# Transposing the rows of a four-layer graph network on VectorE instead of TensorE

## The chip, the cores and the metric

The kernel runs on one core of one Trainium2 chip. The metric is the device time in microseconds (us) of one execution. Three runs of the kernel before gave 2605.30 to 2605.36 us, median 2605.34.

## The reference

The input x holds 64 graphs of 128 nodes with 384 features, adj the 64 adjacency matrices (128x128). Four layers follow one another, each as x = layernorm(x + layer(x, adj)):

```
L0 attention, 12 heads of 32:  q,k,v = x@Wq+bq, x@Wk+bk, x@Wv+bv
   s = q.k/sqrt(32) + beta*adj;  s = -9e15 where adj <= 0;  out = softmax(s) @ v
L1 two graph convolutions:     u = h h^T / sqrt(384);  delta = softmax(u)*adj
   attn = delta / (sum(delta)+1e-10)
   ctx = upper(attn)@(h Wl^T+bl) + diag(attn)*(h Ws^T+bs) + lower(attn)@(h Wr^T+br)
   h = relu(layernorm(ctx)*g + beta)
L2 attention, 12 heads:        s = q.k*384**-0.5 + 2*adj;  out = (softmax(s) @ v) @ Wo^T + bo
   (rows whose scores are all zero give zero)
L3 one more convolution as in L1
```

## The kernel before

The work is five phases: p=0 attention of L0 (with a mask), p=1 and p=2 the two convolutions of L1, p=3 attention of L2 (without a mask), p=4 the convolution of L3. Phases 2 and 4 add a residual and normalise; phase 1 does not. Between phases the rows lie in DRAM (`between_0` to `between_3`). Each phase walks over 32 pairs of graphs. Two graphs make 256 rows, so transposed rows of a pair are 128 partitions x 3 blocks of features x 256 columns, 768 floats per partition.

The projections are made in the form fp32r with a high and a low part of both operands: hi*hi + hi*lo + lo*hi, so three matmuls for each block (`xT_hi`, `xT_lo`, `w_hi`, `w_lo`). Each engine has its program written out by hand as a function `step(i, s)`; engines meet in semaphores alone, and the order of lines in a step is the order of the engine's queue. In step i of an attention phase, TensorE works on the scores, softmax weights and values of pair i, and "opens" pair i+1 (projections q, k, v). In step i of a convolution it does all of pair i.

What brings rows to the projections, before:

- SyncE (`load_x`) loads a pair into `x_in[s]`, 128 partitions of 2 x 384 floats, two pairs ahead, in runs of 1536 bytes.
- TensorE (`transpose_rows`, L391) transposes it with six 128x128 transposes into two banks of PSUM. In an attention step they come at the head (in phase 3 three of them ahead of the first scores, three behind); in a convolution they lie between `context(I, 0)` and `context(I, 1)` at the end of the step. `first_rows` does it for the first pair of the next phase.
- ScalarE rounds the banks to `xT_hi` (`opening_xT`, L731; in convolutions `opening_hT`, L852 and L854, which also copies the rows to `hT`), two instructions of 384 columns each.
- VectorE subtracts to get `xT_lo` (`opening_xT` L1001, `opening_lo` L1345), also two instructions.

`xT_hi` and `xT_lo` have one buffer. In phase 3 (unmasked attention) a step of TensorE is, in order: `weigh_values(I-1, g=1)` (L503), the transposes of graph 0, `scores(g=0)` (L459), transposes of graph 1, `mix_heads(I-1, g=1)` (L519), the q projection (L428), `scores(g=1)`, the k projection, transposes of softmax weights (L485) with the v projections (L444) between them, `weigh_values(g=0)`, transposes of weights for g=1, `mix_heads(g=0)`. VectorE takes the scores out of PSUM (L1045), each after the scores of its graph are done; near the end of a step come the value copies (L1028), `row_mean` (L984), `prepare` (in the first 12 steps: low parts and row means of the next phase's weights), `normalise` (L991, which waits for GpSimd's `y_rstd`, L1438), `residual`. ScalarE's step ends with `copy_probT(I, 1)` (L777). GpSimd's step is `scale_prob(g=0)`, `add_bo` (L1445), `scale_prob(g=1)` (L1462), and `make_rstd` for g=1 of the pair before and for g=0 of this pair.

Of the kernel before, what the change touches and what calls it, by code (L numbers as in the profile page):

```python
# [23 lines left out]
ALU = mybir.AluOpType  # L24
# [11 lines left out]
def build(nc: bass.Bass, t, out: bass.AP):  # L36
# [7 lines left out]
    G2 = 2 * N  # L44
    MASKED = -9000000000000000.0
# [31 lines left out]
    graph_view = lambda a: a.rearrange("(i g) q d -> i g q d", g=2)  # L77
    adj_pairs = t["adj"].rearrange("(i g) q k -> i q g k", g=2)

    ctx = ExitStack()  # L80
    with ctx:
# [21 lines left out]
        x_in = [sb(f"x_in{s}", [128, 2, D]) for s in range(2)]  # L103
# [8 lines left out]
        xT_hi = sb("xT_hi", [128, C, G2], FP32R)  # L112
        xT_lo = sb("xT_lo", [128, C, G2], FP32R)
# [104 lines left out]
        hT_ready, hT_hi_ready, hT_lo_ready = sem("hT_ready"), sem("hT_hi_ready"), sem("hT_lo_ready")  # L218
# [28 lines left out]
        def run_pairs(eng, step, unrolled=2):  # L247
# [5 lines left out]
            with eng.Fori(unrolled // 2, PAIRS // 2 - 1) as half:  # L253
                step(2 * half, 0)
                step(2 * half + 1, 1)
            step(PAIRS - 2, 0)
            step(PAIRS - 1, 1)
# [33 lines left out]

        def is_last(i):
            return isinstance(i, int) and i == PAIRS - 1
# [6 lines left out]
        def _(sp):  # L300
# [13 lines left out]
            def load_x(ph, j, s):  # L314
                J = j + PAIRS * ph["p"]

                hold(sp, rows_transposed, 2 * (J - 1))
# [34 lines left out]
            load_adj(PHASES[0], 1, 1)  # L352
            for ph in PHASES:
# [3 lines left out]
                def step(i, s):  # L357
                    nph, nj = ph, i + 2
                    if isinstance(i, int) and i >= PAIRS - 2:
                        nph, nj = PHASES[ph["p"] + 1] if ph["p"] + 1 < len(PHASES) else None, i + 2 - PAIRS  # L360
                    if nph:
                        load_x(nph, nj, s)
# [11 lines left out]
                run_pairs(sp, step)  # L374
# [7 lines left out]
        def _(pe):  # L382
            def transpose_rows(ph, j, s, banks, frees, graphs=(0, 1)):

                J = j + PAIRS * ph["p"]
                pe.wait_ge(x_loaded[s], slot_count(J, s))
                for g in graphs:
                    for free, count in frees[g]:
                        hold(pe, free, count)
                    for c in range(C):  # L390
                        last = nc.tensor.transpose(banks[g][:, c * 128:(c + 1) * 128],  # L391
                                                   x_in[s][:, g, c * 128:(c + 1) * 128], ident[:, :])
                    last.then_inc(rows_transposed, 1)

            def first_rows(p):

                if p == len(PHASES):
                    return
                ph, before = PHASES[p], PHASES[p - 1] if p else None
                if before is None:  # L400
                    transpose_rows(ph, 0, 0, PROJ_BANKS, [[], []])
                elif before["kind"] == "attention":

                    transpose_rows(ph, 0, 0, RING_BANKS[2:4], [[], []])
                else:
                    pairs = PAIRS * (before["k"] + 1)
                    if ph["kind"] == "gcn":
                        transpose_rows(ph, 0, 0, RING_BANKS[2:4], [[(self_ready, 2 * pairs - 1)], [(sides_ready, 4 * pairs - 1)]])
                    else:
                        transpose_rows(ph, 0, 0, PROJ_BANKS, [[(dT_ready, 2 * pairs - 1)], [(dT_ready, 2 * pairs)]])  # L410

            def attention(ph):
# [3 lines left out]
                xT = {"hi": xT_hi, "lo": xT_lo}  # L416

# [4 lines left out]
                def wide(dst, weight, m, first=False):  # L422

                    steps = [(a, b, c) for c in range(C) for a, b in (("hi", "hi"), ("hi", "lo"), ("lo", "hi"))]
# [7 lines left out]
                def opening_qk(j, weight, in_psum, frees, first=False):  # L432
                    for half, ms in enumerate(((0, 1), (2,))):
                        for free, count in frees[half]:
                            hold(pe, free, count)
                        for n, m in enumerate(ms):
                            last = wide(PROJ_BANKS[half][:, n * G2:(n + 1) * G2], weight, m, first and m == 0)
                        last.then_inc(in_psum, 1)

                def opening_v(J, g):  # L440
# [82 lines left out]
                def step(i, s, main=True):  # L523
# [4 lines left out]
                    rows_free = [[(v_ready, 2 * J - 1)], [(v_ready, 2 * J)]]  # L528
                    if main and ph["masked"]:
                        if opening:  # L530
                            transpose_rows(ph, i + 1, o, PROJ_BANKS, rows_free)
# [5 lines left out]
                    elif main:  # L537
                        if not is_first(i):
                            weigh_values(I - 1, R0 - 2, o, 1)
                        if opening:  # L540
                            transpose_rows(ph, i + 1, o, PROJ_BANKS, rows_free, (0,))
                        scores(I, s, 0, is_first(i))
                        if opening:
                            transpose_rows(ph, i + 1, o, PROJ_BANKS, rows_free, (1,))
                        if not is_first(i):
                            mix_heads(I - 1, 1)
                    if opening:
                        opening_qk(J, 0, q_in_psum, [[(xT_lo_ready, 2 * J + 2), (xT_hi_ready, 2 * J + 2)], []], start)
# [4 lines left out]
                    if opening:  # L553
                        opening_qk(J, 1, k_in_psum, [[(q_ready, 2 * J + 1)], [(q_ready, 2 * J + 2)]])
                    if start:
                        await_weight(2)
                    if ph["masked"]:
                        if main:
                            transpose_prob(I, 0, range(R))
                        if opening:  # L560
                            opening_v(J, 0)
                            opening_v(J, 1)
# [5 lines left out]
                    else:  # L568
                        if main:
                            transpose_prob(I, 0, (0, 1))  # L570
                        if opening:
                            opening_v(J, 0)
                        if main:
                            transpose_prob(I, 0, (2, 3))
                        if opening:
                            opening_v(J, 1)
# [10 lines left out]
                first_rows(ph["p"] + 1)  # L587
                mix_heads(PAIRS * (k + 1) - 1, 1)

            def convolution(ph):  # L590
# [3 lines left out]
                xT = {"hi": xT_hi, "lo": xT_lo}  # L594
# [3 lines left out]
                def products_of_rows(I, g):  # L598
                    n = 2 * I + g
                    pe.wait_ge(hT_ready, n + 1)  # L600
# [6 lines left out]
                def project(I, g, first):  # L607
                    n = 2 * I + g
                    pe.wait_ge(hT_hi_ready, n + 1)
                    pe.wait_ge(hT_lo_ready, n + 1)  # L610
                    frees = {("left", 0): (sides_ready, 4 * I), ("right", 0): (self_ready, 2 * I),
                             ("self", 0): (hT_hi_ready, 2 * I + 1), ("left", 1): (hT_hi_ready, 2 * I + 2),
# [40 lines left out]
                def step(i, s):  # L653
                    I, o = i + PAIRS * k, 1 - s
                    products_of_rows(I, 0)
                    products_of_rows(I, 1)
                    project(I, 0, is_first(i))
                    transpose_delta(I, 0)
                    transpose_delta(I, 1)
                    project(I, 1, False)  # L660
                    context(I, 0, is_first(i))
                    if is_last(i):
                        first_rows(ph["p"] + 1)
                    else:
                        transpose_rows(ph, i + 1, o, RING_BANKS[2:4],
# [900 lines left out]
```

## Time and profile before

| what | before |
|---|---|
| median of three runs | 2605.34 us |
| profiled execution: its time, its span | 2605.74 us, 2604.0 us |
| mean granted clock of TensorE | 0.994 |
| busy: TensorE (PE), VectorE (DVE), ScalarE (ACT), GpSimd (POOL) | 98%, 86%, 67%, 27% |
| DMA: bytes, packets of the queue, share of 16 engines | 210.16 MB, 177904, 26.4% |
| phases from about | 0, 588, 1040, 1488 and 2146 us |

The span runs from the first to the last instruction. "Busy" is the time in which an engine has an instruction under way; instructions of one engine overlap at their ends, so the distance from start to start is shorter than the duration of one. PE busy is modelled and says only that TensorE was seldom left without work.

### The profile page before, as it was taken

To read this page: it belongs to the slowest core of one execution; us is meant where nothing else is said; L and a number is where in the kernel's file an instruction comes from. 1 tells how busy PE (TensorE), PEld (TensorE's weight loads), DVE (VectorE), ACT (ScalarE), POOL (GpSimd) and SP (SyncE) were. 2 spreads that over 40 slices of the span, in tenths; PEclk is the share of its full clock that TensorE was granted. 3 is DMA by queue.
4 is the path that set the end of the run, shared out by engine and by line. 5 is a ranking of instruction groups with operands and counts; after the bars stand their busy time and mean duration, and the time that the engine had idled before them with its cause. 6 is when DMAs were issued, how large, how long until landed. Compare 5 with 4: busy or idle time off the path is not lost.

```text
span 2604.0 us, 73502 instructions
## 1 busy us (share of the span) xinstructions
PE 2556.7 (98%) x21504; PEld 2405.3 (92%) x21504; DVE 2227.8 (86%) x8860; ACT 1736.2 (67%) x6065; POOL 698.4 (27%) x1451
## 2 busy tenths in 40 slices
PE   8999999989999999999999999999999989999998
PEld 7998999979999999999999989999999979999998
DVE  6998888877887877988888889998888888888888
ACT  6888888884554444566565577877777765565655
POOL 0000000001111111333333334443344432333333
PEclk9999999999999999999999999999999999999999
DMA  4222222223222222432332232122212222323322
GB/s 136 66 80 81 74 68 81 78 70 106 65 63 71 64 62 65 136 101 86 96 100 83 88 101 80 61 61 64 78 61 61 66 69 86 101 87 95 100 84 76
DMA packets 178061, 211.72 MB, mean 81 GB/s; under 512 B 13808, under 2 KB 177904, under 8 KB 177904
## 3 DMA queue, kind: packets, MB, share of 16 engines
q1 hardware_dynamic: 177904, 210.16, 26.4%
q14 instruction: 124, 1.02, 0.1%
q8 instruction: 33, 0.54, 0.1%
HBM read 147.20 MB, written 62.91 MB: 81 GB/s over the span
## 4 chain that ended last, share of the span: by engine, by line
PE 96%; DVE 1%; issue 1%; POOL 1%; ACT 1%; DMA 0%; SPq 0%; POOLq 0%; DVEq 0%; ACTq 0%
PE bank L622 34%; PE bank L428 16%; PE bank L444 8%; PE bank L485 7%; PE bank L604 5%; PE bank L391 4%; PE bank L459 4%; PE bank L503 4%; PE bank L519 4%; PE bank L650 4%; PE bank L640 2%; PE bank L641 2%; PE bank L513 1%; PE bank L629 1%; ACT prob L769 0%
## 5 line engine op out<-in xcount | busy, mean ns | idle before, releaser
L769 ACT ACTIVATE prob<-score,neg_max 128x128 f32<-128x128 f32 x1536 | 596.7, 396 | 63.3 <-DVE neg_max L1045 61.9
L622 PE MATMUL bank<-w_hi,xT_hi 128*128 128x384 f32 x1728 | 600.1, 347 | 5.0 <-issue 5.0
L622 PE MATMUL bank<-w_hi,xT_lo 128*128 128x384 f32 x1728 | 583.7, 338 | 0.0
L622 PE MATMUL bank<-w_lo,xT_hi 128*128 128x384 f32 x1728 | 583.4, 338 | 0.0
L428 PE MATMUL bank<-xT_hi,w_hi 128*128 128x256 f32 x1152 | 334.6, 290 | 10.8 <-DVE w_lo L949 6.4
L622 PEld LDWEIGHTS bank<-w_hi,xT_hi 128*128 128x128 f32 x1728 | 325.9, 189 | 5.3 <-issue 5.3
L622 PEld LDWEIGHTS bank<-w_lo,xT_hi 128*128 128x128 f32 x1728 | 326.2, 189 | 0.0
L622 PEld LDWEIGHTS bank<-w_hi,xT_lo 128*128 128x128 f32 x1728 | 325.2, 188 | 0.0
L428 PE MATMUL bank<-xT_hi,w_lo 128*128 128x256 f32 x1152 | 324.7, 282 | 0.0
L428 PE MATMUL bank<-xT_lo,w_hi 128*128 128x256 f32 x1152 | 324.5, 282 | 0.0
L769 ACT ACTIVATION_READ_ACCUMULATOR prob<-score,neg_max 128x1 f32 x1536 | 298.4, 194 | 0.0
L874 ACT ACTIVATE side_hi<-score 128x384 fp32r<-128x384 f32 x192 | 101.0, 526 | 256.6 <-DVE score L1325 256.6
L428 PEld LDWEIGHTS bank<-xT_hi,w_hi 128*128 128x128 f32 x1152 | 218.0, 189 | 21.2 <-DVE xT_lo L1001 12.7
L1487 POOL TENSOR_TENSOR c_rs<-c_var,d_eps 128x1 f32<-128x1 f32 x192 | 61.0, 318 | 615.4 <-ACT prob L701 610.4
L428 PEld LDWEIGHTS bank<-xT_lo,w_hi 128*128 128x128 f32 x1152 | 218.3, 190 | 0.0
L428 PEld LDWEIGHTS bank<-xT_hi,w_lo 128*128 128x128 f32 x1152 | 218.1, 189 | 0.0
L1435 POOL TENSOR_TENSOR y_var<-y_mv,ln_eps 128x1 f32<-128x1 f32 x128 | 27.1, 212 | 699.9 <-DVE y_mv L984 699.9
L485 PE MATMUL bank<-ident,prob 128*128 128x128 f32 x1536 | 207.7, 279 | 4.4 <-POOL prob L1462 3.2
L1325 DVE TENSOR_TENSOR score<-bank,vec 128x384 f32<-128x384 f32 x384 | 205.2, 550 | 3.9 <-PE bank L622 3.9
L869 ACT ACTIVATE score<-bank,d_diag 128x384 f32<-128x384 f32 x192 | 110.2, 574 | 137.1 <-PE bank L622 137.1
L485 PEld LDWEIGHTS bank<-ident,prob 128*128 128x128 f32 x1536 | 175.2, 143 | 19.6 <-issue 12.7
L1345 DVE TENSOR_TENSOR xT_lo<-hT,xT_hi 128x384 fp32r<-128x384 f32 x192 | 107.0, 558 | 96.8 <-ACT xT_hi L854 96.8
(128 smaller groups left out, 6600.0 us busy)
## 6 DMA issues: line engine op xcount, KB each, us to landing
between<-y_out SPq DMA_DIRECT2D x256, 192.0 KB, 1.9
x_in<-between SPq DMA_DIRECT2D x128, 384.0 KB, 3.9
x_res<-between SPq DMA_DIRECT2D x96, 384.0 KB, 3.4
adj_in<-in_adj SPq DMA_DIRECT2D x160, 128.0 KB, 3.1
x_in<-in_x SPq DMA_DIRECT2D x32, 384.0 KB, 4.2
x_res<-in_x SPq DMA_DIRECT2D x32, 384.0 KB, 3.4
out_dram<-y_out SPq DMA_DIRECT2D x64, 192.0 KB, 1.9
w_raw<-in_L_gnn_Wk SPq DMA_DIRECT2D x2, 576.0 KB, 6.3
```

Of the source, the lines that this page charges most:

```text
L391: last = nc.tensor.transpose(banks[g][:, c * 128:(c + 1) * 128], x_in[s][:, g, c * 128:(c + 1) * 128], ident[:, :])
L428: last = nc.tensor.matmul(dst, w[a][:, weight, c, m * 128:(m + 1) * 128], xT[b][:, c, :], start=n == 0, stop=n == len(steps) - 1)
L444: last = nc.tensor.matmul(PROJ_BANKS[g][:, 0:D], xT[a][:, c, g * N:(g + 1) * N], w[b][:, 2, c, :], start=n == 0, stop=n == len(steps) - 1)
L459: last = nc.tensor.matmul(SCORE_BANKS[r][:, m * 128:(m + 1) * 128], qT[s][rows, m, g * N:(g + 1) * N], kT[s][rows, m, g * N:(g + 1) * N], ...
L485: last = nc.tensor.transpose(SCORE_BANKS[r][:, m * 128:(m + 1) * 128], prob[g][:, r, m, :], ident[:, :])
L503: last = nc.tensor.matmul(PAIR_BANKS[g][r * HD:(r + 1) * HD, m * 128:(m + 1) * 128], v[s][:, g, e:e + HD], prob[g][:, r, m, :], start=True ...
L604: last = nc.tensor.matmul(U_BANKS[g][:, 0:N], cols, cols, start=c == 0, stop=c == C - 1)
L622: last = nc.tensor.matmul(dst, xT[a][:, c, g * N:(g + 1) * N], w[b][:, weight, c, :], start=x == 0, stop=x == len(steps) - 1)
L769: last = nc.scalar.activation(prob[g][:, r, m, :], score[g][:, r, m, :], ACT.Exp, bias=neg_max[g][:, hd:hd + 1], scale=-1.0, accum_out=p_s ...
L869: nc.scalar.activation(h_self[g], RING_BANKS[2 - g][:, 0:D], ACT.Copy, scale=d_diag[g][:, 0:1]).then_inc(self_ready, 1)
L1325: nc.vector.tensor_tensor(dst, RING_BANKS[at][:, 0:D], vec[vs][:, b, :], ALU.add).then_inc(sides_ready, 1)
L1345: nc.vector.tensor_tensor(xT_lo[:, :, cols], hT[:, :, cols], xT_hi[:, :, cols].bitcast(FP32), ALU.subtract).then_inc(hT_lo_ready, 1)
```

## The change

TensorE's transposes of the rows are gone. SyncE loads a pair so that each 32x32 block lies ready in `x_in[s]` (partition = block of features x row in the block), which makes each contiguous run 32 floats, 128 bytes, and takes four DMAs of 32 partitions for a pair. VectorE transposes the 32x32 blocks with one instruction on 768 columns into `hT` (now used in all phases). ScalarE makes `xT_hi` from `hT` with one instruction, and GpSimd (attention) or VectorE (convolutions) makes `xT_lo` with one. `xT_hi` and `xT_lo` have two buffers each; `hT` keeps one. In attention phases rows are made ready one step earlier, and loaded one step earlier (`load_x(i+3)`). TensorE waits for both parts of pair i+1 at the head of step i. In phase 0 the first of three blocks of q comes at the head of the step, where the transposes were. The loops of SyncE leave four pairs unrolled at the end.

```diff
+    square_view = lambda a: a.rearrange("g q d -> (g q) d").rearrange("(j n i) (c b e) -> j b i c n e", i=SQ, n=G2 // SQ, c=C, e=SQ)
-                sp.dma_start(x_in[s][:, :, :], pair_view(ph["src"])[j]).then_inc(x_loaded[s], 16)
+                for b in range(128 // SQ):
+                    sp.dma_start(x_in[s][b * SQ:(b + 1) * SQ, :, :, :], square_view(ph["src"])[j, b]).then_inc(x_loaded[s], 16)
...
+                    if ph["kind"] == "attention":
+                        if not is_last(i):
+                            load_x(*rows_of(ph, i + 3), 1 - s)
+                    elif nph:
                         load_x(nph, nj, s)
...
 # TensorE, step of attention
-                    rows_free = [[(v_ready, 2 * J - 1)], [(v_ready, 2 * J)]]
+                    q_free = [[(v_ready, 2 * J - 1)], [(v_ready, 2 * J)]]
+                    ahead = opening and main and ph["masked"]
+                    if opening:
+                        pe.wait_ge(xT_hi_ready, i + 2 + P0)
+                        pe.wait_ge(xT_lo_ready, i + 2 + P0)
+                    if ahead:
+                        opening_qk(o, 0, q_in_psum, q_free, start, (0,))
...
                         if not is_first(i):
                             weigh_values(I - 1, R0 - 2, o, 1)
-                        if opening:
-                            transpose_rows(ph, i + 1, o, PROJ_BANKS, rows_free, (0,))
                         scores(I, s, 0, is_first(i))
-                        if opening:
-                            transpose_rows(ph, i + 1, o, PROJ_BANKS, rows_free, (1,))
                         if not is_first(i):
                             mix_heads(I - 1, 1)
...
 # TensorE, step of convolution
                     context(I, 0, is_first(i))
-                    if is_last(i):
-                        first_rows(ph["p"] + 1)
-                    else:
-                        transpose_rows(ph, i + 1, o, RING_BANKS[2:4], ...)
                     context(I, 1, is_first(i))
...
 # ScalarE
+            def rows_high(ph, j, s):
+                act.wait_ge(rows_transposed, j + 1 + PAIRS * ph["p"])
+                ...
+                nc.scalar.activation(xT_hi[s][:, :, :], hT[:, :, :], ACT.Copy).then_inc(xT_hi_ready, 1)
...
                         copy_probT(I, 0)
+                        if opening and ph["masked"]:
+                            rows_high(*rows_of(ph, i + 2), s)
                         exps(I, 1, (3,))
                         split_weights(p + 1, split_here(p + 1, i))
                         copy_att(I, 0)
                         copy_probT(I, 1)
+                        if opening and not ph["masked"]:
+                            rows_high(*rows_of(ph, i + 2), s)
...
                         exp_u(I, 0)
                         exp_u(I, 1)
+                        rows_high(*rows_of(ph, i + 1), 1 - s)
...
-                    if not is_last(i):
-                        opening_hT(J, 0)
-                        opening_hT(J, 1)
...
 # VectorE
+            def transpose_rows(ph, j, s):
+                dve.wait_ge(x_loaded[s], 4 * slot_count(J, s))
+                hold(dve, xT_lo_ready, J)
+                ...
+                nc.vector.transpose(hT[:, :, :].rearrange("p c q -> p (c q)"),
+                                    x_in[s][:, :, :, :].rearrange("p c n e -> p (c n e)")).then_inc(rows_transposed, 1)
+            def rows_low(ph, j, s):          # the same on GpSimd, for attention
+                dve.wait_ge(xT_hi_ready, j + 1 + PAIRS * ph["p"])
+                nc.vector.tensor_tensor(xT_lo[s][:, :, :], hT[:, :, :], xT_hi[s][:, :, :].bitcast(FP32),
+                                        ALU.subtract).then_inc(xT_lo_ready, 1)
...
 # VectorE, attention step: masked, then unmasked
                             opening_k(J, o, 0)
                             opening_k(J, o, 1)
+                            transpose_rows(*rows_of(ph, i + 2), s)
                         copy_probT_rest(I)
...
                             row_mean(ph, i - 1, 1)
                         prepare(p + 1, i)
+                        if opening:
+                            transpose_rows(*rows_of(ph, i + 2), s)
                         if closing:
                             normalise(ph, i - 1, 1)
...
 # VectorE, convolution step
                         bias_u(I, 1)
+                        transpose_rows(*rows_of(ph, i + 1), o)
...
                         add_self_bias(I, 1)
+                        rows_low(*rows_of(ph, i + 1), o)
                         sum_context(ph, i, 0)
-                    if not is_last(i):
-                        opening_lo(J, 0)
-                        opening_lo(J, 1)
...
 # GpSimd, attention step
                         if not is_first(i):
                             make_rstd(ph, i - 1, 1)
+                    if not is_last(i):
+                        rows_low(*rows_of(ph, i + 2), s)
+                    if main:
                         make_rstd(ph, i, 0)
```

## Rows read from the trace of the kernel before

**Rows 1.** The page, part 1: busy us and share of the span.

```profile
PE 2556.7 (98%) x21504; PEld 2405.3 (92%) x21504; DVE 2227.8 (86%) x8860; ACT 1736.2 (67%) x6065; POOL 698.4 (27%) x1451
```

**Rows 2.** Windows in phases 2 and 3: busy by engine, clock, DMA share, GB/s.

```profile
1200.00:1424.00 224.00, 224.00 (x1346) 214.42 (x1345) 196.92 (x706) 133.45 (x369) 75.62 (x192) 1.00 0.31 94
...
1600.00:2050.00 450.00, 449.06 (x4882) 415.45 (x4881) 405.99 (x1747) 348.97 (x1402) 186.99 (x247) 1.00 0.22 68
```

**Rows 3.** The chain in time in phase 2: start, us, what.

```profile
1304.65 0.66 PE bank L391 x6
...
1318.65 0.66 PE bank L391 x6
```

**Rows 4.** Groups of instructions by line: busy us, mean ns; idle before.

```profile
L1345 DVE TENSOR_TENSOR xT_lo<-hT,xT_hi 128x384 fp32r<-128x384 f32 x192 | 107.0, 558 | 96.8 <-ACT xT_hi L854 96.8
...
L1083 DVE TENSOR_TENSOR prob<-prob,p_scale 128x768 f32<-128x768 f32 x32 | 30.7, 959 | 1.1
...
L1445 POOL TENSOR_TENSOR x_res<-x_res,vec 128x768 f32<-128x768 f32 x32 | 59.0, 1843 | 0.0
...
L1462 POOL TENSOR_TENSOR prob<-prob,p_scale 128x768 f32<-128x768 f32 x96 | 141.4, 1473 | 7.6 <-POOL p_scale L1459 0.2
...
L946 DVE SCALAR_TENSOR_TENSOR w_lo<-w_raw,w_negmean,w_hi 128x384 fp32r<-128x384 f32 x27 | 15.7, 581 | 0.0
```

**Rows 5.** The chain in time, one step of phase 3.

```profile
1788.48 0.88 PE bank L459 x24
...
1801.03 0.79 PE bank L503 x24
1801.82 0.48 PE bank L391 x3
...
1803.65 1.57 PE bank L519 x9
1805.22 3.19 PE bank L428 x27
1808.42 0.88 PE bank L459 x24
```

**Rows 6.** Timeline of VectorE, the same step: start, us, what [idle before].

```profile
1789.52 0.06 DVE L1041 MEMSET turn<- 128x1 f32 x1 [0.30 <-PE bank L459]
...
1799.52 0.17 DVE L984 BATCH_NORM_AGGREGATE y_mv<-y_stats 128x2 f32<-128x6 f32 x1
1800.72 0.48 DVE L991 TENSOR_SCALAR y_out<-y,y_mv,y_rstd 128x384 f32<-128x384 f32 x1 [1.03 <-POOL y_rstd L1438]
```

**Rows 7.** Phase 0: a piece of the chain, and ScalarE's timeline in that step.

```profile
305.20 0.66 PE bank L391 x6
...
322.68 0.66 PE bank L391 x6
...
308.66 0.40 ACT L769 ACTIVATE prob<-score,neg_max 128x128 f32<-128x128 f32 x1 [1.28 <-DVE neg_max L1045]
...
320.96 0.49 ACT L785 ACTIVATE attT<-bank 128x384 f32<-128x384 f32 x1 [1.09 <-PE bank L503]
```

**Rows 8.** Ends of phases 0 and 3 in the chain, and TensorE's window after the first.

```profile
588.79 2.79 issue
591.58 6.28 PE bank L622 x27
...
598.08 4.78 PE bank L622 x27
...
2144.41 2.19 issue
...
592.00:593.00 1.00, 1.00 (x5) 0.50 0.83 189
```

**Rows 9.** A window with one store under way, and a DMA's issue with 384 runs.

```profile
312.00:312.50 0.50, 0.00 (x0) 1.00 0.97 359
...
5.02 0.90 SPq L349 DMA_DIRECT2D bq_col<-in_L_gnn_bq  x1
```

More of the change, by code:

```diff
@@ L111, in build @@
         y_out = [sb(f"y_out{g}", [128, D]) for g in range(2)]
-        xT_hi = sb("xT_hi", [128, C, G2], FP32R)
-        xT_lo = sb("xT_lo", [128, C, G2], FP32R)
+        xT_hi = [sb(f"xT_hi{s}", [128, C, G2], FP32R) for s in range(2)]
+        xT_lo = [sb(f"xT_lo{s}", [128, C, G2], FP32R) for s in range(2)]
         qT = [sb(f"qT{s}", [128, C, G2]) for s in range(2)]
@@ L252, in run_pairs @@
                 return
-            with eng.Fori(unrolled // 2, PAIRS // 2 - 1) as half:
+            with eng.Fori(unrolled // 2, (PAIRS - tail) // 2) as half:
                 step(2 * half, 0)
                 step(2 * half + 1, 1)
-            step(PAIRS - 2, 0)
-            step(PAIRS - 1, 1)
+            for i in range(PAIRS - tail, PAIRS):
+                step(i, i % 2)
         PREPARING = 12
@@ L372, in step @@
                         load_adj(nph, nj, s)
-                run_pairs(sp, step)
+                run_pairs(sp, step, tail=4)
+                if ph["p"] + 1 < len(PHASES) and PHASES[ph["p"] + 1]["kind"] == "attention":
+                    load_x(PHASES[ph["p"] + 1], 2, 0)
                 for g in range(2):
@@ L382, in _ @@
         def _(pe):
[L383 to L404, printed above, removed]
-                else:
[L406 to L410, printed above, removed]
             def attention(ph):
@@ L420, in await_weight, with wide @@
                     pe.wait_ge(w_lo_ready, blocks_before(ph["p"]) + C * n + c + 1)
-                def wide(dst, weight, m, first=False):
+                def wide(dst, s, weight, m, first=False):
+                    xT = {"hi": xT_hi[s], "lo": xT_lo[s]}
                     steps = [(a, b, c) for c in range(C) for a, b in (("hi", "hi"), ("hi", "lo"), ("lo", "hi"))]
@@ L430, in wide, with opening_qk, opening_v @@
                     return last
[L432 to L440, printed above, removed]
+                def opening_qk(s, weight, in_psum, frees, first=False, blocks=range(C)):
+                    for m in blocks:
+                        half, n = m // 2, m % 2
+                        if n == 0:
+                            for free, count in frees[half]:
+                                hold(pe, free, count)
+                        last = wide(PROJ_BANKS[half][:, n * G2:(n + 1) * G2], s, weight, m, first and m == 0)
+                        if m != 0:
+                            last.then_inc(in_psum, 1)
+                def opening_v(J, s, g):
+                    xT = {"hi": xT_hi[s], "lo": xT_lo[s]}
                     hold(pe, k_ready, 2 * J + 1 + g)
@@ L830, in step @@
                             opening_k(J, o, 1)
+                    if not main:
+                        rows_high(ph, 1, 1)
                     if main:
@@ L1430, in _, with rows_low @@
         def _(pool):
+            def rows_low(ph, j, s):
+                if ph is None:
+                    return
+                pool.wait_ge(xT_hi_ready, j + 1 + PAIRS * ph["p"])
+                nc.gpsimd.tensor_tensor(xT_lo[s][:, :, :], hT[:, :, :], xT_hi[s][:, :, :].bitcast(FP32),
+                                        ALU.subtract).then_inc(xT_lo_ready, 1)
             def make_rstd(ph, i, g):
@@ L1534, in _ @@
             pool.wait_ge(consts_set, CONSTS)
+            rows_low(PHASES[0], 0, 0)
             V = 0
```

140 lines of the change are left out of this document (58 added, 82 removed).

## The prediction

> **What bounds the kernel now.** The page comes first: TensorE is busy 98% of the span, VectorE 86%, and every other engine far less [rows 1]. The chain of waits confirms it: wherever I followed it, it is TensorE's work end to end, so a microsecond taken out of TensorE's queue is a microsecond won, as long as what feeds it keeps up. How close the next engine is, the windows tell [rows 2]. In phase 2, VectorE is busy 196.92 us of 224; a pair takes 14.00 us (1318.65 - 1304.65) [rows 3], so 16 pairs give 12.31 us of VectorE each. In phase 3 a pair takes 19.94 us (1808.42 - 1788.48) [rows 5], of which VectorE is busy 405.99/450, or 18.0 us. In phase 0 a pair takes 17.48 us (322.68 - 305.20) [rows 7]. The clock is 1.00 in both windows, and DMA has plenty left (0.31 and 0.22) [rows 2]. What TensorE sheds counts in full, then, and the question for each phase is whether VectorE and the rows still arrive in time.
>
> **Convolutions, 96 pairs.** TensorE loses six transposes, 0.66 us [rows 3], so its pair needs 13.34. VectorE loses two subtractions of 384 (2 x 0.56) and gains a subtraction of 768 (0.96) and the transpose. No row shows a 32x32 transpose. Below stands the 384-wide instruction (0.56), above two passes of the 768-wide one (1.92); the nearest row has the same 768 floats per partition, 0.96 [rows 4], and I take it. VectorE's pair in phase 2 is 12.31 - 1.12 + 0.96 + 0.96 = 13.1, just below 13.34. Phase 1 has no residual and so more room. Making `xT_hi` on ScalarE is hidden: ScalarE is busy 133.45 of 224 us there [rows 2]. The gain is 0.66 x 96 = 63 us. In the twelve steps of phase 2 that also prepare weights (0.58 each low part [rows 4]) VectorE comes out some 0.3 above TensorE: 3 us back. Sum: -60.
>
> The Trainium skill ("VectorE: DVE Perf Modes", The three transpose paths) gives a 128x128 bf16 transpose in 32x32 blocks 311 ns, and I estimate from it about 0.98 us for 768 columns of fp32 at one column per cycle. By that page the sum would not change; no row here shows the operation.
>
> **Phase 0, 31 openings.** TensorE loses 0.66 + 0.11 and could do 16.7. But ScalarE now makes `xT_hi` ahead of the last exponentials and of `copy_att(I, 0)`. A 384-wide copy is 0.49 [rows 7]; of 768, between 0.5 and 0.98, I take 0.9. Before, ScalarE waited 1.09 us for TensorE ahead of that copy, and its first exponential started 3.46 us after the step's head (308.66 - 305.20) [rows 7]. The third of q now at the head, 1.06, in place of 0.66 pushes this to about 3.7; 9.9 us of exponentials end at 13.6, `xT_hi` at 14.5, the last exponentials at 15.8, the copy at 16.3, and TensorE's last mixing and transposes after it end at about 17.0. Gain 0.47 x 31 = 15 us, less 5 where ScalarE also splits weights: -10 (bounds -24 and +5).
>
> **Phase 3 decides.** Here the rows travel a longer way, at the end of a step: VectorE `transpose_rows(i+2)` follows `row_mean` and `prepare`, ScalarE's `rows_high` follows its last copy, GpSimd's `rows_low` comes after that, and TensorE waits for both at the head of step i+1, ahead of `weigh_values`, scores and mixing that don't use them. What is queued behind that wait is all of TensorE. Counting from a head S:
>
> - `weigh_values` 0.79 (S+0.79), scores of graph 0 0.88 (S+1.67). Mixing now waits for ScalarE's copy (0.49) and VectorE's low part (0.56) of the attention result, which the transposes covered: it starts at S+2.0, 0.35 of new idle. It takes 1.57, q 3.19, scores of graph 1 0.88: S+7.66 (before, from `weigh_values` to the same end, 8.27 = 1809.30 - 1801.03; less 0.96 of transposes, plus 0.35) [rows 5].
> - From the end of these scores (1789.36) to the end of `row_mean` (1799.69) 10.33 us pass [rows 5, 6]. VectorE had caught up with its queue at 1789.52 (idle 0.30), and the work between is unchanged, so I keep 10.33: S+18.0.
> - Transpose 0.96: S+18.95. It fits into the 1.03 in which VectorE waited for `y_rstd` [rows 6], so it costs VectorE nothing.
> - `rows_high` 0.9: S+19.9. `rows_low` on GpSimd: two rows for a subtraction-like pass of 768 floats, 1.84 (a sum of two tensors) and 1.47 (a product with a broadcast factor) [rows 4]. It has two full tensors, so 1.84: S+21.8; with the wait's 0.1, S+21.9.
>
> TensorE's own work of the step is 19.94 - 0.96 + 0.35 = 19.33. So it would stand idle 2.6 us at each head, and the pair takes 21.9 in place of 19.94: +2.0 in each of 30 heads, +60. In the first twelve steps `prepare` (0.58 and about as much again for the row means) now lies ahead of the transpose, where idle time took it before: some 10 x 1.2 = +12.
>
> The clock adds to this. After an idle stretch of 2.79 us the granted clock fell to 0.50, which is 1.2 GHz, and the 27 matmuls behind it took 6.28 in place of 4.78; after one of 2.19 they took 6.53 [rows 8]. Idle of 2.6 lies between the two, but comes once every 22 us with other work around it; I let half of 30 heads lose 1.6: +24 (bounds 0 and +48). Phase 3: +96.
>
> **Boundaries and start.** The idle stretches of 2.79 and 2.19 between phases come from rows that were transposed and split only after the last pair; they are ready now: -8 with what the clock loses behind them [rows 8]. At the start three loads of four issues, 768 runs each, stand in SyncE's queue. An issue of 384 runs took 0.90 [rows 9], so the vectors and weights behind them come later: +4 (bounds 0 and +10).
>
> **The small packets.** A pair is 3072 runs of 128 bytes, 192 per DMA engine. One store ran at 0.97 busy and 359 GB/s over 0.5 us [rows 9]: 1536 bytes in some 66 ns per engine. By bytes a run of 128 would cost 5.5 ns; at worst it costs the whole 66. In phase 2 DMA is busy 0.31 x 14 = 4.3 us per pair, of which the old row loads were 1.06 (16 x 66 ns); the other 3.3 leave 10.0 us of 13.34, so up to 52 ns per run stay hidden, and I cost them at nothing. The Trainium skill speaks against this ("DMA: Bandwidth & Descriptors", Specifications): below 512 bytes a transfer leaves line rate. No row here settles how much; a small packet's price is the case below.
>
> **Sum.** -60 - 10 + 96 - 8 + 4 = +22 on the profiled execution's 2605.74, which is 0.4 above the median: 2628.
>
> **Rivals.**
>
> - *Short chain, faster.* `rows_low` costs 1.47, and the idle stays near or under the 2.19 that last cost a clock, without doing so. The pair takes 21.5, phase 3 costs 30 x 1.6 + 12 = +57 to +60: the total is -17 to -14, about 2591. It turns on the chain being some 0.5 us shorter and the clock holding; for it speaks that the price of `rows_low` is bounded by two rows, against it that 2.19 did cost a clock. It decides from an idle of about 2.2 downwards. Chance 0.20.
> - *The wait is hidden altogether* (and the change does only what it says). If the 10.33 shrinks with the load taken off VectorE (two subtractions), TensorE bounds phase 3 as well: -60 - 10 - 30 - 8 + 4 = -104, 2502. Against it: VectorE stood idle ahead of this stretch already. 0.05.
> - *The transpose takes 1.8 to 1.9.* VectorE becomes the bound of phases 2 and 4 (14.0 per pair: 42 us of gain gone), and phase 3 is 0.9 longer per head, +25: 2628 + 67, about 2690. 0.10.
> - *The packets cost more than 52 ns.* At 60 ns a convolution pair with residual takes 192 x 0.060 + 3.3 = 14.8, 1.46 above 13.34, in 64 pairs 93 more: about 2720. It decides from 52 ns on; for it speaks only that a run is a twelfth of those seen, against it that the price would hardly shrink with the bytes at all. 0.10.
>
> **Forecast and range.** The case summed above has 0.50; its own range is 2600 to 2660 (clock +0 or +48, phase 0, start). 0.05 is left for what I don't see. The range 2575 to 2690 takes in the fast rival and the slow transpose, and leaves out the hidden wait and the costly packets. A change under 0.2%, 5 us, can't be told from none. Faster: 0.20 + 0.05 from the two faster cases, 0.25. Same: 0.08, the low edge of the main case (phase 0 at its best, the clock unhurt). Slower: the rest of the main case 0.42, the two slow rivals 0.20 and the unseen 0.05, 0.67.
>
> **What would show it.** Right: TensorE waits some 2.6 us at each head of phase 3, put down to GpSimd's `xT_lo`, period near 21.9, dips of the granted clock there alone; convolution pairs at 13.34; phase 0 near 17.0; transpose 0.96, `rows_low` 1.84; DMA share above 26%, below 60%. Wrong: a DMA as the releaser of VectorE's transpose, VectorE above 99% in phase 2, or phase 3 at 19.3 per pair.

## The result, and the profile after

The changed kernel takes 2656.34 us (median of four runs, 2654.28 to 2659.3), against 2605.32 before: a ratio of 1.0197, 95% interval 1.0179 to 1.0214. It is 51 us slower. The sign, the place and the main mechanism were forecast. The size was not: +22 us had been forecast, though 2656 lies inside the stated range. The profiled execution took 2659.3 us, its span is 2657.4.

The page of the kernel after, busy time and the two rows of slices that changed:

```profile
PE 2493.9 (94%) x20544; PEld 2335.1 (88%) x20544; DVE 2296.5 (86%) x8795; ACT 1669.8 (63%) x5713; POOL 814.1 (31%) x1516
...
PE   7999999989999999999999888888888888999998
...
PEclk9999999999999999999999988989999999999999
...
q1 hardware_dynamic: 636144, 210.19, 32.7%
```

(In the second and third row each digit is a fortieth of the span: the busy share, or the granted clock, in tenths.) TensorE lost 63 us of work against [rows 1] and yet ends later: its share is 94%, and the digits show where. From slice 23 to 34, which is phase 3, it is busy below 90%, and only there do slices of the clock fall to 8. The sections of the program, cut at the same instructions in both traces (start to the first q; to the first product of rows of phase 1; to the last of phase 2; to the first of phase 4; to the end of the span):

| us | start | phase 0 | phases 1, 2 | phase 3 | phase 4 |
|---|---|---|---|---|---|
| before | 12.05 | 575.05 | 887.38 | 668.43 | 461.09 |
| after | 15.61 | 573.64 | 846.02 | 785.70 | 436.43 |
| difference | +3.6 | -1.4 | -41.4 | +117.3 | -24.7 |
| forecast | +4 | -10 | -43 | +96 | -25 |

The forecasts of the last row are the prediction's terms, the 8 us of the boundaries divided between phases 1 and 4, where the idle stretches of [rows 8] lay.

TensorE's waits in phase 3 of the kernel after (line waited at, what released it: us in all, times, longest):

```profile
PE bank L494 <- POOL xT_lo L1416: 90.3, 28, 5.4
...
PE bank L510 <- DVE attT_lo L1089: 1.2, 4, 0.3
```

Nearly all of it is one wait, of `weigh_values` at a step's head, for the low part of rows that `weigh_values` doesn't read. How that low part comes late is seen in the timeline of one step (start, duration, line, idle before). The head before this one was at 1990.51:

```profile
1998.55 0.95 PE L450 MATMUL bank<-kT,qT 32*128 32x128 f32 x24
...
2009.65 0.17 DVE L986 BATCH_NORM_AGGREGATE y_mv<-y_stats 128x2 f32<-128x6 f32 x1
2009.74 0.94 DVE L966 STREAM_TRANSPOSE hT<-x_in 128x768 f32<-128x768 f32 x1
...
2010.72 0.84 ACT L694 ACTIVATE xT_hi<-hT 128x768 fp32r<-128x768 f32 x1 [0.44 <-DVE hT L966]
...
2011.64 1.80 POOL L1416 TENSOR_TENSOR xT_lo<-hT,xT_hi 128x768 fp32r<-128x768 f32 x1 [0.82 <-ACT xT_hi L694]
...
2013.89 0.88 PE L494 MATMUL bank<-prob,v 128*32 128x128 f32 x16 [2.73 <-POOL xT_lo L1416]
```

The scores of graph 1 end at 1999.50, `row_mean` at 2009.82: 10.32 us, where [rows 5, 6] gave 10.33. Then transpose, high part and low part follow each other end to end, in 0.94, 0.84 and 1.80 us. Between the low part's end at 2013.44 and TensorE's first matmul lie 0.45 us more, for which the prediction had 0.1. The period is 2013.89 - 1990.51 = 23.38 against 19.94.

The granted clock behind the head at 1990.51 (windows: length, busy of PE, PEld, DVE, ACT, POOL, then clock, DMA share, GB/s):

```profile
1990.00:1991.00 1.00, 0.49 (x12) 0.47 (x16) 0.00 (x0) 0.00 (x0) 0.75 (x3) 0.63 0.72 223
1991.00:1992.00 1.00, 1.00 (x24) 0.60 (x16) 0.00 (x0) 0.00 (x0) 0.00 (x0) 0.50 0.85 281
1992.00:1993.00 1.00, 1.00 (x23) 1.00 (x24) 0.39 (x1) 0.49 (x1) 0.00 (x0) 0.50 0.72 113
1993.00:1994.00 1.00, 1.00 (x14) 0.78 (x11) 0.17 (x1) 0.00 (x0) 0.00 (x0) 0.66 0.86 136
1994.00:1995.00 1.00, 1.00 (x8) 1.00 (x7) 0.87 (x8) 0.08 (x1) 0.00 (x0) 1.00 0.78 125
```

After 2.75 us of idle the clock is at 0.50, that is 1.2 GHz, for about 3.4 us. From head to scores of graph 1 it takes 8.04 us here (1998.55 - 1990.51). At the head before, it took 7.01, although the idle stretch was as long:

```profile
1968.15 0.86 PE L494 MATMUL bank<-prob,v 128*32 128x128 f32 x24 [2.73 <-POOL xT_lo L1416]
...
1975.16 0.95 PE L450 MATMUL bank<-kT,qT 32*128 32x128 f32 x24
```

So 7.00 is the time without a loss, and what each of 28 heads takes above it is the clock's price. It is 1.0 to 1.3 in 21 of the heads, 1.8 to 2.4 in four with the longer idle stretch of the steps that prepare weights, and 0.0 in three. The sum is 32.9 us.

The three spared heads start at 1828.13, 1968.15 and 2108.09: where the idle stretches are equal it is every sixth head. So which head loses the clock is regular and no draw; the trace doesn't show by what rule. Windows behind these three heads, as above but of 3 us:

```profile
1829.00:1832.00 3.00, 2.68 (x35) 2.49 (x36) 2.43 (x18) 1.67 (x8) 0.00 (x0) 1.00 0.88 165
1969.00:1972.00 3.00, 2.68 (x37) 2.49 (x36) 2.40 (x18) 1.65 (x7) 0.00 (x0) 1.00 0.90 176
2109.00:2112.00 3.00, 2.68 (x35) 2.49 (x36) 2.46 (x18) 1.70 (x8) 0.00 (x0) 1.00 0.88 165
```

In phase 0, TensorE's waits in 31 pairs (window 30 to 570) are these two, about 0.65 us for a pair:

```profile
PE bank L450 <- DVE neg_max L1039: 10.1, 31, 0.9
PE bank L416 <- ACT qT L735: 9.9, 31, 0.3
```

L450 are the scores of graph 1, which wait until VectorE has taken those of graph 0 out of PSUM. L416 is the k projection, which waits for ScalarE's copies of q; these stand behind the first six exponentials in its queue. At the mixing behind ScalarE's last copy, where the prediction had the pair end, TensorE doesn't wait.

The convolutions did what was forecast. In the chain of phase 4 the products of rows follow at 13.34 us (2247.74 - 2234.40), where [rows 3] had 14.00:

```profile
2234.40 1.34 PE bank L595 x12
...
2247.74 1.34 PE bank L595 x12
```

Groups by line, for the prices that the prediction had to bound (busy us, mean ns | idle before):

```profile
L966 DVE STREAM_TRANSPOSE hT<-x_in 128x768 f32<-128x768 f32 x160 | 155.6, 972 | 15.2 <-DMA x_in<-in_x 6.3 <-issue 4.1 <-DMA x_in<-between 1.0
...
L694 ACT ACTIVATE xT_hi<-hT 128x768 fp32r<-128x768 f32 x160 | 135.6, 847 | 97.4 <-DVE hT L966 97.4
...
L1416 POOL TENSOR_TENSOR xT_lo<-hT,xT_hi 128x768 fp32r<-128x768 f32 x65 | 118.1, 1816 | 88.3 <-ACT xT_hi L694 88.3
...
L974 DVE TENSOR_TENSOR xT_lo<-hT,xT_hi 128x768 fp32r<-128x768 f32 x95 | 90.3, 950 | 0.0
```

### The profile page after: what moved, and what is told of

Same layout as the page of the kernel before. It is cut to its first block and busy times, and to the rows that moved or that the text cites. A ratio compares the mean times of both kernels' runs of the same rounds, so it can differ in the third digit from the quotient of the medians.

```text
span 2657.4 us, 72016 instructions
## 1 busy us (share of the span) xinstructions
PE 2493.9 (94%) x20544; PEld 2335.1 (88%) x20544; DVE 2296.5 (86%) x8795; ACT 1669.8 (63%) x5713; POOL 814.1 (31%) x1516
## 2 busy tenths in 40 slices
DMA packets 636298, 211.71 MB, mean 80 GB/s; under 512 B 513008, under 2 KB 636144, under 8 KB 636144
## 3 DMA queue, kind: packets, MB, share of 16 engines
q1 hardware_dynamic: 636144, 210.19, 32.7%
q14 instruction: 123, 1.01, 0.1%
## 5 line engine op out<-in xcount | busy, mean ns | idle before, releaser
L416 PE MATMUL bank<-xT_hi,w_hi 128*128 128x256 f32 x1152 | 336.6, 292 | 27.3 <-ACT w_hi L682 15.6
L416 PE MATMUL bank<-xT_lo,w_hi 128*128 128x256 f32 x1152 | 324.7, 282 | 0.0
L416 PE MATMUL bank<-xT_hi,w_lo 128*128 128x256 f32 x1152 | 324.4, 282 | 0.0
L416 PEld LDWEIGHTS bank<-xT_hi,w_hi 128*128 128x128 f32 x1152 | 218.3, 189 | 38.9 <-issue 18.2
L416 PEld LDWEIGHTS bank<-xT_lo,w_hi 128*128 128x128 f32 x1152 | 218.4, 190 | 0.0
L416 PEld LDWEIGHTS bank<-xT_hi,w_lo 128*128 128x128 f32 x1152 | 218.0, 189 | 0.0
L494 PE MATMUL bank<-prob,v 128*32 128x128 f32 x3072 | 120.5, 294 | 99.5 <-POOL xT_lo L1416 90.3
L494 PEld LDWEIGHTS bank<-prob,v 128*32 128x32 f32 x3072 | 82.3, 115 | 130.6 <-issue 122.0
L694 ACT ACTIVATE xT_hi<-hT 128x768 fp32r<-128x768 f32 x160 | 135.6, 847 | 97.4 <-DVE hT L966 97.4
```

What stands on the lines that cost most here:

```text
L416: last = nc.tensor.matmul(dst, w[a][:, weight, c, m * 128:(m + 1) * 128], xT[b][:, c, :], start=n == 0, stop=n == len(steps) - 1)
L494: last = nc.tensor.matmul(PAIR_BANKS[g][r * HD:(r + 1) * HD, m * 128:(m + 1) * 128], v[s][:, g, e:e + HD], prob[g][:, r, m, :], start=True ...
L694: nc.scalar.activation(xT_hi[s][:, :, :], hT[:, :, :], ACT.Copy).then_inc(xT_hi_ready, 1)
```

## The experiments

Four of the runs take one suspected cost out of the changed kernel each, the others try repairs. All ratios are against the kernel before on the same chip.

**1. The place of the wait (`late_wait`).**

```diff
-                    if opening:
+                    if opening and not (main and not ph["masked"]):
                         pe.wait_ge(xT_hi_ready, i + 2 + P0)
                         pe.wait_ge(xT_lo_ready, i + 2 + P0)
...
                     if opening:
+                        if main and not ph["masked"]:
+                            pe.wait_ge(xT_hi_ready, i + 2 + P0)
+                            pe.wait_ge(xT_lo_ready, i + 2 + P0)
                         opening_qk(o, 0, q_in_psum, q_free, start, (1, 2) if ahead else range(C))
```

> The changed kernel, with TensorE's wait for xT_hi and xT_lo in the steps of phase 3 moved from the step's head to just ahead of the q projection; nothing else. Theory (the place of the wait costs phase 3 its time, since weighing, scores and mixing are queued behind it): the rows are ready some 22.4 us after a head, q starts at 19.3 + 3.7 = 23.0, so a pair takes 19.3 to 19.5 in place of 23.5 (20.0 where weights are prepared), the clock stays at 1.00, and the total is about 2525 us (2515 to 2540). Rival (the chain of rows over VectorE, ScalarE and GpSimd is the bound wherever TensorE waits): a pair stays above 22 and the total above 2610.

Measured: 2538.4 us, ratio 0.9744 (0.9728 to 0.9761). Phase 3 takes 667.3 us instead of 785.7. Not one matmul, copy or transfer was taken away; only the place of two waits in TensorE's queue changed. In its window of phase 3 the clock is whole:

```profile
1800.00:2090.00 290.00, 280.70 (x3086) 259.67 (x3084) 261.00 (x1122) 225.57 (x904) 148.60 (x179) 1.00 0.27 67
```

and its chain in time has the head's `weigh_values` at

```profile
1802.05 0.79 PE bank L494 x24
1805.88 0.79 PE bank L494 x24
...
1821.66 0.79 PE bank L494 x24
```

so a pair takes 1821.66 - 1802.05 = 19.61. The theory holds. It missed by 13 us because a pair that prepares weights takes 20.5, not 20.0 or less, the last of them 23.3 (it also centres vectors), and because the others take 19.6, with 0.3 us of waiting left at the mixing; run 8 takes up the first.

**2. The clock behind the head (`warm_head`).**

```diff
+                    if opening and main and not ph["masked"]:
+                        hold(pe, v_ready, 2 * J - 1)
+                        for _ in range(20):
+                            nc.tensor.transpose(PROJ_BANKS[0][:, 0:128], ident[:, :], ident[:, :])
```

> The changed kernel, with 20 more 128x128 transposes of the identity (results not used) on TensorE ahead of the wait at the head of each step of phase 3, about 2.2 us in which it was idle; output unchanged. Theory (of each head, 1.1 to 1.3 us, in all about 33 us, are lost to a granted clock of 0.50 that follows the idle stretch): from a head to the scores of graph 1 it takes 7.0 in every step instead of 8.1, and the total falls by about 33, to 2623 us. Rival (what follows the head is slow for another reason, weights or operands that come late): no change, 2656, or slower.

Measured: 2628.71 us, ratio 1.0095 (1.0078 to 1.0111), 28 less than the changed kernel, with more work on TensorE. Phase 3 falls from 785.7 to 756.8. TensorE's waits from 1800 to 2100 in that run:

```profile
PE bank L494 <- POOL xT_lo L1420: 7.6, 13, 0.6
```

Idle stretches of 0.6 us are left, and from head to scores it takes 7.01 to 7.07 in each of those heads; a pair takes 22.4 instead of 23.4 to 23.6. In the steps that prepare weights 1.75 us of idle were left, and there two heads in eight still take 8.2; a third does behind 3.26 us: some 3.5 us of the 33. This shows that the time behind the heads was the clock's.

**3. `prepare` ahead of the transpose (`prep_behind`).**

```diff
-                        prepare(p + 1, i)
                         if opening:
                             transpose_rows(*rows_of(ph, i + 2), s)
+                        prepare(p + 1, i)
```

> The changed kernel, with VectorE's transpose of the rows ahead of `prepare` in phase 3 instead of behind it. Theory (in the steps that prepare weights its 1.2 us lie on the chain that TensorE waits for, with more of the clock lost behind the longer idle stretch): the first eleven heads wait 2.75 instead of 3.95 and a pair there takes 23.5 instead of 25.1, so the total is 16 to 18 us lower, 2639. Rival (prepare is hidden): within 5 us of 2656.

Measured: 2635.44 us, ratio 1.0117 (1.01 to 1.0134); phase 3 is 20.1 us shorter, more than the 16 to 18 expected. All heads now wait 2.7 to 2.8 us, also the one behind the last step that prepares weights, which had waited 5.44.

**4. The size of the packets (`long_runs`).**

```diff
-                    sp.dma_start(x_in[s][b * SQ:(b + 1) * SQ, :, :, :], square_view(ph["src"])[j, b]).then_inc(x_loaded[s], 16)
+                    sp.dma_start(x_in[s][b * SQ:(b + 1) * SQ, :, :, :].rearrange("p c n e -> p (c n e)").rearrange("p (g d) -> p g d", g=2),
+                                 pair_view(ph["src"])[j][b * SQ:(b + 1) * SQ]).then_inc(x_loaded[s], 16)
```

> The changed kernel with the same four loads of 32 partitions for a pair, but each in runs of 1536 bytes as before, not of 128; the features then lie in the wrong place, so its output isn't the reference's. Theory (the small packets cost nothing outside the start): 2652 to 2656 us, DMA share back to about 26%. Rival (the transfers hold the rows up or contend): 2640 or less.

Measured: 2655.22 us, 1 us from the changed kernel. The packets cost no time anywhere but in the DMA engines:

```profile
q1 hardware_dynamic: 185584, 210.19, 25.6%
```

Against 32.7% with 636144 packets, that is 0.327 x 2657.4 - 0.256 x 2654.5 = 189 us more of 16 engines for 450560 more packets of the same bytes, 6.7 ns for each. With the 66 ns of [rows 9] for 1536 bytes I estimate a run of 128 bytes at about 66 / 12 + 6.7 x 11 / 12 = 11.7 ns of an engine, twice its share by bytes, and far from the 52 at which it would have counted.

**5. The low part on VectorE (`low_on_vector`).**

```diff
                         residual(i, I, s, 0)
+                        if opening:
+                            rows_low(*rows_of(ph, i + 2), s)
                         row_stats(ph, i, 0)
...
-                    if not is_last(i):
+                    if not is_last(i) and (ph["masked"] or not main):
                         rows_low(*rows_of(ph, i + 2), s)
```

> The changed kernel, with the low part of the rows in the steps of phase 3 made by VectorE, behind the residual of graph 0, instead of by GpSimd; the wait at the head stays. The chain of rows should end about 0.65 us earlier (VectorE starts at 11.83 and needs 0.96, GpSimd ended at 13.44 on the same scale), so TensorE's idle stretch at a head falls from 2.75 to about 2.1 us, 20 us in 30 heads. Theory A (an idle stretch of 2.1 costs the clock as 2.75 does): 2636 us. Theory B, the condition of the prediction's fast rival (at 2.1 us the clock stays at 1.00): the 33 us behind the heads go too, 2603 us.

Measured: 2622.22 us, ratio 1.0071 (1.0054 to 1.0087): between the two theories. The idle stretch is 1.92 to 1.99 where no weights are prepared, and there 8 of 17 heads lose the clock, every second one; of the heads that wait 3.0 to 3.1 all eight do. Two heads in a row, with their windows:

```profile
1919.75 0.86 PE L494 MATMUL bank<-prob,v 128*32 128x128 f32 x24 [1.92 <-DVE xT_lo L974]
...
1941.36 0.86 PE L494 MATMUL bank<-prob,v 128*32 128x128 f32 x24 [1.94 <-DVE xT_lo L974]
```

```profile
1921.00:1922.00 1.00, 0.68 (x21) 0.49 (x14) 0.80 (x5) 0.16 (x1) 0.04 (x1) 1.00 0.83 276
...
1943.00:1944.00 1.00, 1.00 (x17) 0.78 (x14) 0.39 (x2) 0.00 (x0) 0.00 (x0) 0.50 0.85 249
```

Nearly equal idle stretches, one clock at 1.00 and one at 0.50. (In the changed kernel the heads at 1968.15 and 2013.89 waited 2.73 us each; the first kept the clock, the second lost it.) So what grows with the idle stretch is the share of heads that lose the clock: none of 17 at 0.6 and two of eight at 1.75 (run 2), about half at 1.92, and 25 of 28 at 2.7 to 5.4. The safe side from which the fast rival decided, "about 2.2 downwards", isn't there: 1.92 and 1.75 are below it.

**6. Scores first in phase 0 (`scores_first`).**

```diff
                         if not is_first(i):
-                            weigh_values(I - 1, R0 - 2, o, 1)
+                            pe.wait_ge(probT_ready, 6 * I)
                         scores(I, s, 0, is_first(i))
                         if not is_first(i):
+                            weigh_values(I - 1, R0 - 2, o, 1)
+                        if ahead:
+                            opening_qk(o, 0, q_in_psum, q_free, start, (1,))
+                        if not is_first(i):
                             mix_heads(I - 1, 1)
```

> The changed kernel; in phase 0 TensorE does the scores of graph 0 ahead of weigh_values (still behind the first block of q), and the second block of q ahead of mix_heads. Theory (in phase 0 ScalarE sets the period, its first exponential 4.33 us behind the head because the block of q, the weighing and the scores come first): exponentials start 0.8 us earlier, the period falls from 17.37 to TensorE's own 16.7 and the total by about 20, to 2636 us. Rival (TensorE or VectorE sets the period at 17.4): within 5 us of 2656.

Measured: 2643.25 us, ratio 1.0151 (1.0134 to 1.0168). Phase 0 is 16.4 us shorter (557.27 for 573.64). The scores of graph 0 in two steps, TensorE's timeline:

```profile
302.81 0.95 PE L450 MATMUL bank<-kT,qT 32*128 32x128 f32 x24
...
319.67 0.95 PE L450 MATMUL bank<-kT,qT 32*128 32x128 f32 x24
```

16.86 per pair instead of 17.37. TensorE's two waits of phase 0 are nearly gone:

```profile
PE bank L450 <- DVE neg_max L1043: 2.4, 3, 1.0
PE bank L416 <- ACT qT L739: 1.1, 4, 0.3
```

The first exponential comes 3.44 us behind the head instead of 3.93 (0.5 earlier, not 0.8, and 4.33 in the expectation was too late). So what set the period was the way from the head over the scores of graph 0 to VectorE and to ScalarE's first exponentials and copies of q. With it shortened, TensorE's own work is the bound, within 0.2 us. The second block of q was moved in the same edit, and the run doesn't part the two moves.

**7. Weights first, and four edits at once (`weights_first`, `all_mended`).**

```diff
-            load_x(PHASES[0], 0, 0)
             for c in range(C):
                 sp.dma_start(w_raw[:, 0, c, :], ...).then_inc(w_first_loaded[c], 16)
             load_weights(PHASES[0])
+            load_x(PHASES[0], 0, 0)
```

> The changed kernel with SyncE issuing the weights ahead of the first four loads of rows. Theory (the 3.6 us lost at the start are issues of rows ahead of the weights, for which TensorE's first q waits): the first q comes 2 to 3 us earlier, 2653.5 us. Rival (the rows are as late as the weights): no change.

Measured: 2659.6 us, no gain; the first q starts at 17.62. The theory falls: the rows now land so late that VectorE's first transpose starts at 13.24, not at 6.27. In the changed kernel it is the load of vectors that VectorE waits for ahead of its low parts of the weights. The first line is of this run, the second of the changed kernel:

```profile
13.24 0.98 DVE L966 STREAM_TRANSPOSE hT<-x_in 128x768 f32<-128x768 f32 x1 [13.24 <-DMA x_in<-in_x]
...
14.90 4.31 DVE L930 TENSOR_TENSOR w_lo<-w_raw,w_hi 128x384 fp32r<-128x384 f32 x9 [7.65 <-DMA vec<-in_L_gnn_bv]
```

Runs with the start as in the changed kernel had their first q anywhere from 13.1 to 15.7, so less than 2 us can't be read from one run here.

> The changed kernel with four edits together: the wait ahead of q in phase 3, prepare behind the transpose, scores first in phase 0, weights first at the start. If each cost is its own: 2538 less 9 (the steps of phase 3 with prepare at 19.6 instead of 20.5), less 20, less 2.5, so about 2507 us. Rival (VectorE or ScalarE takes over once TensorE is freed in phase 0, and the edits overlap): 2520 or more.

Measured: 2549.27 us, ratio 0.9787 (0.9771 to 0.9804), which is 11 slower than the late wait alone. Phase 0 kept its gain (557.69), phase 3 lost 22 against run 1 (689.58), all of it in the steps that prepare weights, which take 23.4. Of the four edits only that of run 3 touches these steps beside the late wait, and without it (run 8) the loss is gone: good by itself, it is bad beside the late wait. Timeline of such a step:

```profile
1575.45 1.81 POOL L1423 TENSOR_TENSOR xT_lo<-hT,xT_hi 128x768 fp32r<-128x768 f32 x1 [0.91 <-ACT xT_hi L701]
1575.60 1.87 DVE L1000 TENSOR_SCALAR y_out<-y,y_mv,y_rstd 128x384 f32<-128x384 f32 x1
```

`normalise` on VectorE now comes behind `prepare`, and so meets GpSimd's low part. It takes 1.87 us; the same instruction takes 0.48 when GpSimd is quiet [rows 6], and it ends 0.21 after GpSimd's. Behind it the residual, the statistics and the low part of the attention result are late, and TensorE stood 2.68 us at the mixing. In run 3 `normalise` took 1.86 in eight steps too, but there TensorE stood at its head for the same low part, so it cost nothing.

**8. Repairs kept to what helps (`two_mended`, `three_mended`).** The first is the edits of runs 1 and 6. The second also moves `prepare`:

```diff
                         softmax_rcp(i, I, 0, 0)
+                        if closing:
+                            prepare(p + 1, i - 1)
                         take_scores(I, s, 1, 0)
...
-                        prepare(p + 1, i)
                         if opening:
                             transpose_rows(*rows_of(ph, i + 2), s)
```

> The changed kernel with the late wait in phase 3 and the scores first in phase 0, and nothing else. Phase 3 as in the run with the late wait alone (667 us), phase 0 as in the run with the scores first (557 us): 2538 - 16 = 2522 us. Rival (the two meet somewhere): 2530 or more.

> The same with `prepare` of phase 3 moved on VectorE from the end of a step to the middle of the next, between the softmax of graph 0 and the scores of graph 1, where VectorE waits 2 us for TensorE. Theory (in the steps that prepare weights, what makes a pair 20.5 instead of 19.6 is VectorE's queue at the step's end, where the low part of the attention result comes too late): 0.9 x 10 = 9 us less, 2513 us. Rival (the scores of graph 1 are delayed by as much): 2522.

Measured, in this order: 2522.04 us, ratio 0.9684 (0.9668 to 0.97), and 2511.8 us, ratio 0.9645 (0.9629 to 0.9661). Both came within 2 us of what was expected. The last is 92 us faster than the kernel before on its chip (2604.01). In phase 3 of it:

```profile
1600.00:2050.00 450.00, 441.35 (x4799) 409.56 (x4801) 408.15 (x1730) 351.41 (x1405) 230.52 (x275) 1.00 0.28 67
```

TensorE is busy 441 of 450 us, and VectorE 408 us, much as in [rows 2].

## Why the prediction came out too small

- **Convolutions: right.** -41.4 and -24.7 against -43 and -25. The transpose, taken from its bounds of 0.56 and 1.92 as 0.96, costs 0.97, and the low part 0.95. The pair at 13.34 was met, and VectorE, forecast at 13.1 of it, is just not the bound. In the steps of phase 2 that prepare weights a pair takes 13.6.
- **Small packets: right.** 11.7 ns each, hidden (run 4). The Trainium skill ("DMA: Bandwidth & Descriptors", Specifications) says that transfers below 512 bytes leave line rate. The trace agrees: a run of 128 bytes costs about 11.7 ns where its share by bytes is 5.5. Whether anything waits for it the page doesn't decide, and here nothing does.
- **Phase 3, the mechanism: right; the size: this is the step that failed.** "So it would stand idle 2.6 us at each head" measured 2.73 to 2.79, and 3.9 to 4.0 where weights are prepared (2.6 + 1.2 forecast). Run 1 shows that it was the wait's place. But the term came to 117 us, not 96, for two reasons. First, the clock: "I let half of 30 heads lose 1.6: +24". 25 of 28 lose it, mostly 1.15 at a time and up to 2.4 behind the longer idle stretches, 32.9 in all: 9 us more. Half of the heads would have been right for an idle stretch of 1.92 (run 5). Second, the length of the chain: between heads without a loss it is 22.36 (1990.51 - 1968.15), not 21.9, 13 us in 28. From the low part's end to TensorE's first matmul it takes 0.45, not 0.1, and the way to the scores of graph 1 takes 7.00 where the sum had 6.78 (7.66 less 0.88). That is 0.57; about 0.1 was won back by `rows_high` and `rows_low`, 0.84 and 1.80 for 0.9 and 1.84, and by roundings of the sum.
- **Phase 0: right in direction, too good by 9 us, and the path was another.** 17.37 per pair where 17.0 was forecast and TensorE's own work is 16.7. The prediction let the pair end behind ScalarE's last exponentials and `copy_att`, with TensorE waiting for them at the mixing. The trace has no wait there; the 0.65 us are lost early in the step, ahead of the scores of graph 1 and of the k projection, for VectorE's `neg_max` and ScalarE's `qT`. Run 6 shows that it is this way that binds. ScalarE's first exponential, from which the prediction counted, came 3.9 behind the head, not 3.7.
- **Boundaries: right.** In phases 1 and 4 it took 18.59 and 17.95 us from the first pair's products of rows to the second's, and takes 13.25 and 13.26. Less the 0.7 that every pair of a convolution gains, that is 8.5, for 8 forecast.
- **Start: about right.** +3.6 for +4 in the profiled run, with 2.6 us of scatter between runs (13.1 to 15.7). The vectors do come later, as forecast: VectorE's low parts of the weights, which wait for them, start at 14.90.
- **The rivals.** The short chain (0.20) failed twice over: `rows_low` costs 1.80, not 1.47, and the clock has no safe side at 2.2 us. The slow transpose and the costly packets are excluded by their rows. The wait hidden altogether is what run 1 makes of it, with the wait in another place. Even so phase 3 gained 1 us (667 against 668 before) and not the 30 of that rival: a pair takes 19.6, not 19.0, and more where weights are prepared.

## What to carry to other kernels

A wait put at the head of a step costs whatever is queued behind it, also what needs none of its data: put it directly ahead of the first instruction that reads the operand, and here 118 us come back for two lines. Where a chain over three engines comes late, add TensorE's restart (0.45 us here) and the clock behind each idle stretch to the length of the wait. Don't price the clock by a threshold taken from single stretches: here the share of heads that lost it rose with the stretch, from none at 0.6 us to 25 of 28 at 2.7 and above. Edits that help alone can hurt together when they bring two engines to the same moment, so a repair has to be timed in company.

## What the runs showed of the hardware

- **VectorE beside GpSimd.** `normalise` on VectorE, 384 floats from SBUF to SBUF with two values for each row, took 1.87 instead of 0.48 us in eight steps of run 7 in which GpSimd's subtraction of 768 floats (1.81) had begun 0.15 before it. In phase 0 of the changed kernel it came 1.32 behind GpSimd's start in 19 steps and took 0.72 to 0.73. In both it ended 0.21 to 0.22 behind GpSimd's end: it waits for GpSimd and isn't slowed in proportion. One of the 19:

```profile
305.50 1.83 POOL L1416 TENSOR_TENSOR xT_lo<-hT,xT_hi 128x768 fp32r<-128x768 f32 x1 [0.23 <-ACT xT_hi L694]
...
306.82 0.72 DVE L993 TENSOR_SCALAR y_out<-y,y_mv,y_rstd 128x384 f32<-128x384 f32 x1
```

Other work of VectorE beside the same pass kept its price in run 1: the statistics of a row 0.55, the low part of the attention result out of PSUM 0.53. The Trainium skill ("GPSIMD Engine Reference", 1. Specifications) has the interfaces to SBUF shared with VectorE, with contention for instructions in a 2-port mode or with two SBUF inputs; the trace agrees for this one, if it runs in such a mode, which no row shows.
- **The clock.** Idle stretches of 1.92 and 1.94 us were followed by a granted clock of 1.00 at one head and 0.50 at the next, and stretches of 0.6 us by no loss in any of 17 heads. Which heads lost it was regular (every second at 1.92, five of six at 2.75). A fall cost mostly 1.0 to 1.3 us with TensorE at work behind it, and up to 2.4 in steps that prepare weights.
- **VectorE's transpose of 32x32 blocks** on 768 columns of fp32 costs 0.97 us, much as the product of as many floats in [rows 4] (0.959).
